# Reordered slots and a shorter look-ahead in the software pipeline of a cross-attention stage

## The edit

The look-ahead of loads, statistics and input transposes falls from 8, 7, 6 to 7, 6, 5 batches, and the projections of queries and keys are made one slot later in the life of a pair: queries four and keys three slots ahead of the pair's first batch, where they were five and four ahead. Inside a slot, TensorE makes the first half of the scores of batch s+1 at the slot's start, and the first half of the transposed scores of batch s ahead of the transpose of t and the projection. ScalarE takes the exponentials of that half ahead of the projection's high part. VectorE takes the statistics of the incoming batch behind the first maximum and the inputs' low part.

```diff
--- before.py
+++ after.py
@@ -155,7 +155,7 @@
     return mm
 
 
-AHEAD_LOAD, AHEAD_STATS, AHEAD_TURN, AHEAD_V = 8, 7, 6, 2
+AHEAD_LOAD, AHEAD_STATS, AHEAD_TURN, AHEAD_V = 7, 6, 5, 2
 
 
 def slots(eng, n):
@@ -380,8 +380,8 @@
 
     def projection(s, r, j):
 
-        which = (r + 1) % 2
-        return which, Batch(r, j, 5 - which)
+        which = r % 2
+        return which, Batch(r, j, 4 - which)
 
     SECOND, LOW = (1, 2), (2, 1)
 
@@ -398,10 +398,10 @@
         @block.sync
         def _(sp):
             def write_stage(s, which, at):
-                sp.wait_ge(sh, s + 6)
+                sp.wait_ge(sh, s + 5)
                 sp.sem_inc(K.passed, 1)
                 sp.dma_start(image(which, at, SECOND[which]), staged(0)).then_inc(wrote_second, 16)
-                sp.wait_ge(sl, s + 6)
+                sp.wait_ge(sl, s + 5)
                 sp.sem_inc(K.passed, 1)
                 sp.dma_start(image(which, at, LOW[which]), staged(1)).then_inc(wrote_low, 16)
 
@@ -587,8 +587,8 @@
 
             def project(s, which, at):
                 pe.wait_ge(xlo, at.b + 2)
-                if not first(s + 5, 1):
-                    pe.wait_ge(sl, s + 5)
+                if not first(s + 4, 1):
+                    pe.wait_ge(sl, s + 4)
                 w = (wq, wk)[which]
                 for m in range(DC):
                     k = 0
@@ -627,25 +627,25 @@
 
             for s, r, j in slots(pe, n):
                 which, at = projection(s, r, j)
+                if inside(s + 1, n):
+                    scores(Batch(r, j, 1), 0)
                 if inside(s - 1, n):
                     scores_turned(Batch(r, j, -1), 1)
                 if inside(s + AHEAD_V, n):
                     project_v(s, r, Batch(r, j, AHEAD_V))
                 if inside(s + AHEAD_TURN, n):
                     turn_inputs(s, Batch(r, j, AHEAD_TURN))
-                if inside(s + 1, n):
-                    scores(Batch(r, j, 1), 0)
                 if inside(s - 1, n):
                     weigh(Batch(r, j, -1), 0, (r - 1) % 4)
                     weigh(Batch(r, j, -1), 1, (r - 1) % 4)
                 if inside(s + 1, n):
                     scores(Batch(r, j, 1), 1)
+                if inside(s, n):
+                    scores_turned(Batch(r, j, 0), 0)
                 if inside(s - 2, n):
                     turn_t(s, s - 2)
                 if inside(at.b, n):
                     project(s, which, at)
-                if inside(s, n):
-                    scores_turned(Batch(r, j, 0), 0)
                 if inside(s - 2, n):
                     route(s - 2)
                 if inside(s - 1, n):
@@ -703,14 +703,14 @@
                 act.activation(t[:, :], row(b), ACT.Identity, bias=sh2[:, 0:1], scale=rs2[:, 0:1]).then_inc(ts, 1)
 
             def write_first(s, which, at):
-                act.wait_ge(sh, s + 6)
+                act.wait_ge(sh, s + 5)
                 act.dma_start(image(which, at, 0), staged(0)).then_inc(wrote_first, 16)
 
             def project_high(s, which):
-                act.wait_ge(pj, s + 6)
-                if not first(s + 5, 1):
-                    act.wait_ge(wrote_first, 16 * (s + 5))
-                    act.wait_ge(wrote_second, 16 * (s + 5))
+                act.wait_ge(pj, s + 5)
+                if not first(s + 4, 1):
+                    act.wait_ge(wrote_first, 16 * (s + 4))
+                    act.wait_ge(wrote_second, 16 * (s + 4))
                 for m in range(DC):
                     cp = act.activation(stg[:, 0, m, :], qkbank[:, m * PT:(m + 1) * PT], ACT.Identity,
                                         bias=bias[:, which, m:m + 1])
@@ -729,11 +729,10 @@
                 if inside(s - 2, n):
                     normalise_out(s - 2)
                     t_out(s - 2)
-                if inside(at.b, n):
-                    project_high(s, which)
                 if inside(s, n):
                     exponents(s, 0)
                 if inside(at.b, n):
+                    project_high(s, which)
                     write_first(s, which, at)
                 if inside(s + AHEAD_STATS, n):
                     normalise_in(s + AHEAD_STATS)
@@ -797,9 +796,9 @@
                                 ).then_inc(lgs, 1)
 
             def project_low(s, which):
-                dve.wait_ge(sh, s + 6)
-                if not first(s + 5, 1):
-                    dve.wait_ge(wrote_low, 16 * (s + 5))
+                dve.wait_ge(sh, s + 5)
+                if not first(s + 4, 1):
+                    dve.wait_ge(wrote_low, 16 * (s + 4))
                 for m in range(DC):
                     ins = dve.scalar_tensor_tensor(stg[:, 1, m, :], qkbank[:, m * PT:(m + 1) * PT],
                                                    bias[:, which, m:m + 1], stg[:, 0, m, :], ALU.add, ALU.subtract)
@@ -809,12 +808,12 @@
                 which, at = projection(s, r, j)
                 if inside(s - 2, n):
                     residual(s - 2)
-                if inside(s + AHEAD_STATS, n):
-                    stats(Batch(r, j, AHEAD_STATS))
                 if inside(s + 1, n):
                     unit_max(s + 1, 0)
                 if inside(s + AHEAD_TURN, n):
                     inputs_low(Batch(r, j, AHEAD_TURN))
+                if inside(s + AHEAD_STATS, n):
+                    stats(Batch(r, j, AHEAD_STATS))
                 if inside(s - 1, n):
                     context(s - 1)
                 if inside(s + 1, n):
```

## The computation

```python
def xattn(Q, K, V, mask, ...):
    q = split_heads(Q @ Wq.T + bq); k = split_heads(K @ Wk.T + bk); v = split_heads(V @ Wv.T + bv)
    scores = einsum('bhqd,bhkd->bhqk', q, k) / sqrt(16)
    scores = where(mask == 0, -1e9, scores)
    ctx = einsum('bhqk,bhkd->bhqd', softmax(scores), v)
    return merge_heads(ctx) @ Wo.T + bo
x = x + tanh(g_xattn[0]) * xattn(layernorm(x), ctx, ctx, mask, ...)
x = x + tanh(g_ffn[0]) * moe(layernorm(x))          # logits = layernorm(x) @ Wr, then top-1 experts
x = x + tanh(g_xattn[1]) * autocorrelation_attention(layernorm(x), ctx, ctx, ...)
x = x + tanh(g_ffn[1]) * ternary_mlp(layernorm(x))
```

## Where the time went without the edit

| | |
|---|---|
| median of 3 runs | 3508.2 us (3505.04 to 3509.92) |
| profiled execution | 3505.04 us, its span 3503.1 us |
| mean granted TensorE clock | 0.947 |
| TensorE matmul busy | 3002.4 us (86%) |
| VectorE busy | 2298.8 us (66%) |
| ScalarE busy | 1757.8 us (50%) |
| GpSimd busy | 1077.3 us (31%) |
| attention stage in steady state, 600 to 1000 us | TensorE 364.8, VectorE 354.1, ScalarE 249.8 us busy |

### One profiled run, no edit

The page is one execution under the profiler, slowest core; times in us unless marked ns, Lnnn a source line. Parts: engine busy times, 40 slices in busy tenths (PEclk is TensorE's granted clock), DMA queues, the critical chain, the costliest instruction groups (busy, mean ns, idle before and its releaser), DMA issues. The chain is left out here.

```text
span 3503.1 us, 92581 instructions
## 1 busy us (share of the span) xinstructions
PE 3002.4 (86%) x28905; PEld 2103.8 (60%) x29070; DVE 2298.8 (66%) x5092; ACT 1757.8 (50%) x3413; POOL 1077.3 (31%) x1990
## 2 busy tenths in 40 slices
PE   3999999999999811399999999988997997999998
PEld 2766767667777611166666666655664894555554
DVE  3888888889888788322222222226775337999997
ACT  1666666666666535322222222214553337888886
POOL 2222222222222147500111011007774902333333
PEclk8999999999999956699999999989998999999999
DMA  3455554455554323412222222113332552323332
GB/s 98 131 140 136 140 135 130 132 140 139 137 140 136 81 67 117 117 49 73 73 73 65 55 75 52 50 39 101 106 106 80 140 148 73 90 85 90 90 88 62
DMA packets 429002, 348.60 MB, mean 100 GB/s; under 512 B 197459, under 2 KB 404310, under 8 KB 428886
## 3 DMA queue, kind: packets, MB, share of 16 engines
q1 hardware_dynamic: 356342, 244.19, 26.9%
q10 hardware_dynamic: 56448, 54.54, 4.6%
q0 software_dynamic: 16096, 48.25, 4.4%
HBM read 164.73 MB, written 142.77 MB: 88 GB/s over the span
## 5 line engine op out<-in xcount | busy, mean ns | idle before, releaser
L1245 PE MATMUL d_hb<-d_tT,d_w 128*128 128x512 bf16 x1820 | 453.0, 384 | 145.1 <-DMA d_tT<-parts 109.0
L1303 DVE SCALAR_TENSOR_TENSOR d_hT<-d_hb,d_hT 128x512 bf16<-128x512 f32 x320 | 221.3, 691 | 540.6 <-ACT d_hT L1283 540.6
L1283 ACT ACTIVATE d_hT<-d_hb 128x512 bf16<-128x512 f32 x320 | 191.0, 597 | 546.9 <-PE d_hb L1245 546.9
L1257 PE MATMUL d_yb<-d_w,d_hT 128*128 128x256 bf16 x3840 | 458.4, 273 | 0.0
L1257 PEld LDWEIGHTS d_yb<-d_w,d_hT 128*128 128x128 bf16 x3840 | 375.8, 98 | 94.9 <-issue 0.5
L1245 PEld LDWEIGHTS d_hb<-d_tT,d_w 128*128 128x128 bf16 x1920 | 186.1, 99 | 331.3 <-issue 135.4
L758 DVE TENSOR_REDUCE a_negm<-a_s 128x8 f32<-128x1024 f32 x256 | 311.8, 1218 | 9.5 <-PE a_s L513 9.0
L669 ACT ACTIVATE a_pT<-a_st,a_maddT 128x1024 f32<-128x1024 f32 x256 | 285.2, 1114 | 18.6 <-PE a_st L527 17.6
L1867 PE MATMUL h_bank<-h_xT,h_wf 128*128 128x512 bf16 x960 | 249.9, 380 | 26.4 <-DMA h_xT<-parts 16.3
L1879 PE MATMUL h_bank<-h_wp,h_hT 128*128 128x256 bf16 x2048 | 265.1, 273 | 0.7 <-DVE h_hT L2088 0.7
L483 POOL TENSOR_SCALAR a_ve<-a_mv 128x1 f32<-128x1 f32 x128 | 24.3, 190 | 778.3 <-DVE a_mv L753 778.3
(11 more groups left out here) (291 smaller groups left out, 6473.4 us busy)
## 6 DMA issues: line engine op xcount, KB each, us to landing
stacked<-a_stg SPq DMA_DIRECT2D x256, 128.0 KB
a_qst<-stacked SPq DMA_DIRECT2D x128, 192.0 KB
a_kst<-stacked SPq DMA_DIRECT2D x128, 192.0 KB
parts<-a_zeros SPq DMA_DIRECT2D x128, 160.0 KB
eout<-d_ys ACTq DMA_DIRECT2D x40, 512.0 KB
xres<-x SPq DMA_DIRECT2D x128, 128.0 KB
a_cin<-ctx SPq DMA_DIRECT2D x128, 128.0 KB
stacked<-a_stg ACTq DMA_DIRECT2D x128, 128.0 KB, 2.3
```

Of the source, the lines that this page charges most:

```text
L1245: mm = pe.matmul(bank[:, 0:G], w1[:, ep, wp, c * FF + f * P:c * FF + (f + 1) * P], tT[:, p, tp, c, :], start=k == 0, stop=k == 5)
L1257: mm = pe.matmul(yb[s][:, 0:D], hT[:, f % RING, hp, s * P:(s + 1) * P], w2[:, ep, wp, f * D:(f + 1) * D], start=f == 0 and hp == 0 and wp ...
L1283: act.activation(hT[:, f % RING, 0, :], hb[f % 2][:, 0:G], ACT.Relu).then_inc(hh, 1)
L1303: dve.scalar_tensor_tensor(hT[:, f % RING, 1, :], hb[f % 2][:, 0:G], 0.0, hT[:, f % RING, 0, :], ALU.max, ALU.subtract).then_inc(hl, 1)
```

## Measured

The edit cost 3.5% of the run time.

The changed kernel took 3632.0 us (median of 4 runs, 3625.42 to 3634.34) against 3507.4 us for the kernel before: slower, a ratio of 1.035 (95% interval 1.0336 to 1.0364). That is 124.6 us, or 1.95 us for each of the 64 pairs of batches. The profiled execution has a span of 3621.2 us, and all of the loss lies in the attention stage.

The account below looks back on a forecast made before the run. VectorE was taken as nearest to having no slack, busy 354 of 400 us. Of a 51 us ceiling the wait for the stacks would give back somewhat more than half: 3508 - 20 = 3488 us, range 3452 to 3516.

Parts of the forecast that it names:

- TensorE would stand for the stacks in every second slot: Attention stage, TensorE at the first scores: a 1.3 us wait in every second slot, where it stood 0.7 us for the residual.
- The stall takes back somewhat more than half of the saving: Attention stage: TensorE's wait for the stacks gives back somewhat more than half of the 51 us ceiling, leaving 20 us.
- the forecast net: Attention stage: the ceiling less what the wait for the stacks gives back, 20 us off 3508 us.
- Moving the statistics behind the maximum frees VectorE of the context's wait: VectorE, attention stage: statistics move 1.2 + 0.7 us later, so the context has landed; 16.8 us idle in 44 slots ends.
- The ceiling of 51 us: VectorE, attention stage: the most the ended waits could save, (16.8 + 0.7) / 44 = 0.4 us in each of 128 slots.
- The early scores free the maximum of its wait: VectorE, attention stage: first scores made at the slot's start end the maximum's wait, 0.69 us in one slot.
- The time ends above 3508 us through the shorter lead of the key projection: Attention stage: key projection written one slot before its read, stacks land later, +32 us, 3540 us; chance of slower 0.20.

## Review

### Why the prediction was wrong

The prediction was 3488 us, 20 us faster; the kernel became 125 us slower. The main cause is that TensorE asks for the stacks at the slot's start, before their DMA has landed. It waits 42.7 us in 20 pairs of slots, 2.1 us each, and behind nearly every one of these waits its clock falls to the lower level while it catches up. Two runs show that the early scores are the cause: that move alone, made in the kernel before, cost 114 us (3620.2 us), and taking it back only in the slots that follow a read of the stacks brought the changed kernel to 3507.8 us, ratio 1.0005 to the kernel before.

- *TensorE would stand for the stacks in every second slot, and the work behind moves with it.* Right, but the stall was undersized: 1.3 us, where it is 2.1 us on average. The prediction read one slot, in which the key stack's reads began 3.25 us before the transposed maximum. The mean is 3.03 us in the kernel before and 2.78 us in the changed one, so that TensorE arrives sooner after the reads have begun. The prediction also estimated that the stacks land 4.0 us after their last read is issued. One slot of the changed kernel has 3.95 us (702.98 to 706.93), but its stall of 1.78 us is the shortest of 20; the mean stall puts the landing at about 4.3 us.
- *The stall takes back somewhat more than half of the saving: 31 of 51 us, some 0.5 us per pair, as it replaces 0.7 us of waiting for the residual.* This is the step that failed. The wait for the residual did shrink (26.4 to 4.6 us in 400 us), but the prediction had no term for the clock. With the clock held up by filler matmuls in the stall, the kernel took 3551.7 us; the fall of the granted clock behind each stall was worth the 80 us between this and the changed kernel. In the 5.3 us behind one stall its means were 0.76 and 0.62, the weighted sum's 16 matmuls took 1.08 us for 0.64 us, and VectorE stood 1.34 us for the inputs and 1.04 us for the weighted sum. The one slot of the changed kernel in which the clock stayed up behind a stall of 2.00 us took 10.21 us, the 19 others 11.71 us. The sum fails without the clock too: 3551.7 us is 45 us, or 0.7 us per pair, above the kernel before, where the forecast net was 0.3 us per pair below it. How these 65 us divide into a dearer stall and a smaller saving was not separated, and a small part of them may be the filler's own time. The Trainium skill, "TensorE: Matmul & The Clock Gate", section "HAM oscillation — how this bites in real kernels", describes a loop that waits for a DMA in each round and starts each round at the lower clock. The trace agrees with this pattern, though the waits of the page's example are about 3 to 5 us long and those here 2.1 us: the clock fell behind 19 of 20 waits, and its mean over 400 us was 0.92 where it was 1.00.
- *Moving the statistics behind the maximum frees VectorE of the context's wait, up to 0.4 us per slot.* The idle time ahead of them did go, from 16.8 us to 0.0 us in 400 us, but the move by itself has the opposite sign. Alone it cost 90 us (3594.3 us, with the mean clock at 0.94): the statistics had been the work that covered VectorE's wait for the first scores. Without them it stood 50.4 us in 41 slots for these, 1.2 us each. With the scores put back to their old place in the changed kernel, putting the statistics back as well took it from 3579.4 to 3515.0 us and this wait from 47.4 to 4.6 us. The ceiling of 51 us counted the wait that the move ends and not the one that it uncovers.
- *The early scores free the maximum of its wait.* Right in the slots without a fresh read: given the late statistics, making the scores early there is worth 72 us (3579.4 us without, 3507.8 us with). The two moves belong together in these slots, and together they do gain a little: with the scores early only there, these slots take 8.61 us, where the kernel before has 8.78 us and the changed kernel with both moves taken back 9.00 us. But the wait that the prediction named was not a regular one. In the kernel before, VectorE waited for the first scores once in 44 slots (0.7 us), in the very slot that the prediction read, and there the clock was at its lower level when these scores were made.
- *The time ends above 3508 us through the shorter lead of the key projection.* Wrong cause. The early scores alone lost 114 us with the lead at its old length, and with the scores and the statistics put back and the shorter lead kept, the kernel took 3515.0 us, 10 us over the kernel before. This 10 us was not split between the shorter look-ahead and the early transposed scores and exponentials.

Together the two moves lose 125 us, less than the sum of what each loses alone (114 and 90 us). The waits fit this: with both moves VectorE waits for the first scores in 20 slots only (15.8 us in 400 us), and with the late statistics alone in 41 (50.4 us).

### What to carry to other kernels

Before an instruction is moved forward on its engine, look up when each of its operands really lands: in a strict order a wait that comes 2 us early holds everything behind it. The gain is then to be sought only where the operands are there: here in every second slot. Before work is moved out of the place ahead of a wait, ask what wait it was covering there; a listed idle time is only the part that was left uncovered. A stall on TensorE is to be priced with the lower clock that may follow it, and matmuls put into the stall are a quick test of that share.

### What the runs showed of the hardware

I had not expected the clock to fall on stalls this short. In one slot of the changed kernel TensorE was idle for 1.78 us in one piece ahead of the scores, with 0.24 us before the transposed maximum, and the granted clock then fell from 1.00 to a mean of 0.76 and 0.62. It fell behind 19 of the 20 stalls between 600 and 1000 us, and with 16 matmuls in the stall the 400 us mean rose from 0.92 to 0.99. The length of the stall alone does not decide it: behind the one of 2.00 us at 745 us it stayed at 1.00. It also fell, less often (mean 0.95 and 0.94), in the two kernels where TensorE did not wait for the stacks but VectorE and TensorE stood for each other in every slot: the changed kernel with the scores put back, and the kernel before with the late statistics.

Even the kernel before shows it, once in these 400 us, behind a wait of TensorE of only 0.68 us for the residual. It is the slot from which the prediction read its rows, and it takes 10.33 us where the mean is 9.18 us:

```profile
612.85:615.30 2.45, 1.77 (x16) 1.23 (x16) 1.69 (x5) 1.82 (x3) 0.19 (x1) 0.75 1.03 251
615.30:618.50 3.20, 3.20 (x66) 2.62 (x68) 2.16 (x4) 1.47 (x3) 2.06 (x7) 0.66 0.52 155
```
